# Neighbour sums turned around onto halves of TensorE's columns

### Which function is being tuned?

```python
# layer 0
aggregated = x @ W_obj + b_obj + A.T @ (x @ W_nobj + b_nobj) + r @ W_rel + b_rel
scores     = ((x @ Wa_w[:d]) + (r @ Wa_w[d:]).T + Wa_b) * A
attention  = softmax(scores, axis=1)
attn_agg   = einsum('ij,ik->ik', attention, aggregated)
x1 = layernorm(x + x @ W_skip + b_skip + attn_agg)
# layer 1: each row weighs its last 100 neighbours by powers of 1/2, by rank from the end
rank = cumsum(A != 0, axis=1); deg = rank[:, -1:]; k = minimum(deg, 100)
pos  = rank - (deg - k)
w    = (A != 0) * where(pos > 0, 0.5 ** (k - pos), 0)
out  = layernorm(x1 + w @ (x1 @ W1) + b1)
```

### What was edited?

The sums of the first pass change sides: a `y` part of 64 columns is now the weights, and 512 columns of the adjacency stream through; two such matmuls use the left and the right half of the array's columns and write partitions 0 to 63 and 64 to 127 of `acc[q]`. The order within a unit changes to one row tile at a time. The score matmuls are split into two halves of 64 columns as well. `acc[q]` now holds sums transposed, so it is copied to SBUF (`turned`), by ScalarE for q = 3 and 2 and by VectorE for q = 1 and 0, transposed back by TensorE in four 128 x 128 pieces, and then added by `combine`.

```diff
             def save_acc(q):                                  # ScalarE
+                act.wait_ge(unit_read, GROUPS * UNITS - q)
+                nc.scalar.activation(acc_copy(q), acc[q][:, :], ACT.Copy).then_inc(acc_saved, 1)
...
                     for t in range(GT):
                         exps(g, q, t)
+                        if (g, t) == (GROUPS - 1, 1) and q in (1, 2):
+                            save_acc(q + 1)
...
             def combine(q):                                   # VectorE
-                dve.wait_ge(unit_read, GROUPS * UNITS - q)
+                dve.wait_ge(acc_turned, UNITS - q)
...
-            unit(g + 1, 2, extra=chain([None], combines([3])))
+            unit(g + 1, 2, extra=chain([None] * 3, combines([3])))
             unit(g + 1, 1, extra=chain(sum_batch(0), sum_batch(1)))
             unit(g + 1, 0)
             late_max(FIRST_TILES - 1)
-            for _ in chain(paced(share_a(1)), combines([2, 1, 0])):
+            for _ in paced(share_a(1)):
                 pass
-            jobs = []
+            save_acc(1)
+            save_acc(0)
+            combine(2)
+            jobs = [combines([1])]                             # and combines([0]) at j == 2
...
-                for b in range(QB):                            # TensorE, a unit
-                    if b % 2 == 0:
-                        t = b // 2
...
-                        for h in range(2):
-                            last = mm(zb[n % 2][:, h * ZC:(h + 1) * ZC], z_rows[:, row * P:(row + 1) * P], z_cols[:, unit_cols(q, h * ZC, ZC)],
-                                      start=True, stop=True)
-                        last.then_inc(z_ready, 1)
-                    for t in range(GT):
-                        row = (GROUPS - 1 - g) * GT + t
-                        for k in range(3):
-                            last = mm(acc[q][:, b * D:(b + 1) * D], upper(unit_area(g, q)[:, t, b * P:(b + 1) * P]), parts[:, row + 1, k * D:(k + 1) * D],
-                                      start=g == 0 and b == 0 and t == 0 and k == 0, stop=True, skip_group_check=True)
+                for t in range(GT):
...
+                    for h in range(2):
+                        for half in (0, P // 2):
+                            last = mm(zb[n % 2][half:half + P // 2, h * ZC:(h + 1) * ZC], z_rows[:, row * P + half:row * P + half + P // 2],
+                                      z_cols[:, unit_cols(q, h * ZC, ZC)], start=True, stop=True, skip_group_check=True)
+                    last.then_inc(z_ready, 1)
+                    for k in range(3):
+                        for h in range(2):
+                            last = mm(acc[q][h * D:(h + 1) * D, :], parts[:, row + 1, k * D:(k + 1) * D], upper(unit_area(g, q)[:, t, h * ZC:(h + 1) * ZC]),
+                                      start=g == 0 and t == 0 and k == 0, stop=True, skip_group_check=True)
                 last.then_inc(unit_read, 1)
+            def turn(q):
+                pe.wait_ge(acc_saved, UNITS - q)
+                for i in range(0, ZC, P):
+                    last = nc.tensor.transpose(acc[q][:, i:i + P], acc_copy(q)[:, i:i + P], identf[:, :])
+                last.then_inc(acc_turned, 1)
             for g in range(GROUPS):
                 for q in reversed(range(UNITS)):
                     unit(g, q)
+                    if g == GROUPS - 1 and q in (1, 2):
+                        turn(q + 1)
...
                 count(2 * j + 1)
+                if j in (1, 3):
+                    turn(1 if j == 1 else 0)
```

More of the change, by code:

```diff
@@ L133, in build @@
         rest = sb("rest", [P, BT, D], fp32)
+        turned = sb("turned", [P, 2, ZC], fp32)
         identf = sb("identf", [P, P], fp32)
@@ L170, in build @@
         max_ready, late_max_ready = sem("max_ready"), sem("late_max_ready")
-        unit_read, acc_added = sem("unit_read"), sem("acc_added")
+        unit_read, acc_saved, acc_turned, acc_added = sem("unit_read"), sem("acc_saved"), sem("acc_turned"), sem("acc_added")
         share_in, share_out = sem("share_in"), sem("share_out")
@@ L237, in panel, with acc_copy @@
             return area_a[:, t, unit_cols(UNITS - 1 - u)]
+        def acc_copy(q):
+            return turned[:, q % 2, :]
         def sums_of(m):
@@ L463, in exps, with save_acc @@
                                      accum_out=sums[:, g * GT + t, q:q + 1]).then_inc(exped, 1)
+            def save_acc(q):
+                act.wait_ge(unit_read, GROUPS * UNITS - q)
+                nc.scalar.activation(acc_copy(q), acc[q][:, :], ACT.Copy).then_inc(acc_saved, 1)
             def share_exp(part):
@@ L642, in polish, with save_acc @@
                 nc.vector.scalar_tensor_tensor(inv, half, 1.5, inv, ALU.add, ALU.mult).then_inc(done, 1)
+            def save_acc(q):
+                dve.wait_ge(unit_read, GROUPS * UNITS - q)
+                dve.wait_ge(acc_turned, UNITS - q - 2)
+                return nc.vector.tensor_copy(acc_copy(q), acc[q][:, :]).then_inc(acc_saved, 1)
             def combine(q):
                 rows = slice(q * QB, (q + 1) * QB)
-                dve.wait_ge(unit_read, GROUPS * UNITS - q)
+                dve.wait_ge(acc_turned, UNITS - q)
                 dve.wait_ge(biased, GROUPS)
-                return nc.vector.tensor_tensor(agg[:, rows, :], acc[q][:, :].rearrange("p (t d) -> p t d", d=D), agg[:, rows, :],
-                                               ALU.add).then_inc(acc_added, 1)
+                kept = agg[:, rows, :].rearrange("p (h t) d -> p h t d", h=2)
+                return nc.vector.tensor_tensor(kept, acc[q][:, :].rearrange("p (t h d) -> p h t d", h=2, d=D), kept, ALU.add).then_inc(acc_added, 1)
             def combines(panels):
@@ L733, in _ @@
                         jobs.append(keep_x1(b))
+                if j == 2:
+                    jobs.append(combines([0]))
                 if j == 30:
@@ L798, in unit @@
                     pe.wait_ge(y_split, g + 1)
-                for b in range(QB):
-                    if b % 2 == 0:
-                        t = b // 2
-                        n = u * GT + t
-                        row = (GROUPS - 1 - g) * GT + t
-                        if n >= 2:
-                            pe.wait_ge(scored, n - 1)
-                        for h in range(2):
-                            last = mm(zb[n % 2][:, h * ZC:(h + 1) * ZC], z_rows[:, row * P:(row + 1) * P], z_cols[:, unit_cols(q, h * ZC, ZC)],
-                                      start=True, stop=True)
-                        last.then_inc(z_ready, 1)
-                    if g == 0 and b == 0:
+                for t in range(GT):
+                    n = u * GT + t
+                    row = (GROUPS - 1 - g) * GT + t
+                    if n >= 2:
+                        pe.wait_ge(scored, n - 1)
+                    for h in range(2):
[3 more added lines that the diff above has]
+                    last.then_inc(z_ready, 1)
+                    if g == 0 and t == 0:
```

### What does the profiler show before the change?

The page is one execution under the profiler, slowest core; times in us unless marked ns, Lnnn a source line. Parts: engine busy times, 40 slices in busy tenths (PEclk is TensorE's granted clock), DMA queues, the critical chain, the costliest instruction groups (busy, mean ns, idle before and its releaser), DMA issues.

```text
span 373.8 us, 12457 instructions
## 1 busy us (share of the span) xinstructions
PE 334.4 (89%) x4936; PEld 218.4 (58%) x4936; DVE 292.0 (78%) x544; ACT 324.2 (87%) x554; POOL 140.4 (38%) x295
## 2 busy tenths in 40 slices
PE   3998989999989899998859999999999999999970
PEld 3976767677767676766634544444445555555440
DVE  3777989899989899998975788777767676665475
ACT  1668888999898989897897999999999999999861
POOL 5715558511111111111780474647372907000042
PEclk9999999999999999999998999999999999999995
DMA  7999899999999999999999999999999999999213
GB/s 272 416 408 407 302 364 369 412 408 408 406 409 405 408 405 408 408 407 409 407 406 409 409 407 408 409 406 408 408 409 408 405 410 407 407 408 323 78 30 84
DMA packets 40745, 139.02 MB, mean 372 GB/s; under 512 B 6896, under 2 KB 7280, under 8 KB 40688
## 3 DMA queue, kind: packets, MB, share of 16 engines
q1 hardware_dynamic: 40400, 138.00, 94.1%
q10 hardware_dynamic: 288, 0.23, 0.2%
HBM read 137.17 MB, written 1.05 MB: 370 GB/s over the span
## 4 chain that ended last, share of the span: by engine, by line
PE 68%; DMA 15%; DVE 7%; issue 6%; ACT 4%; SPq 0%; DVEq 0%; ACTq 0%
PE acc L817 22%; PE acc L851 15%; PE zb L807 14%; PE zb L835 12%; DMA ahead<-in_adj_t 9%; DMA area_a<-in_adj_t 4%; PE zb L777 4%; DVE scores L601 2%; ACT scores L461 2%; ACT area_z L499 1%; DMA ahead<-in_xr_t 1%; PE zb L867 1%; PE acc L764 1%; DVE ahead L725 1%; DVE ln L634 1%
## 5 line engine op out<-in xcount | busy, mean ns | idle before, releaser
L499 ACT ACTIVATE area_z<-zb,floor 128x512 uint16<-128x512 f32 x264 | 158.2, 715 | 6.4 <-PE zb L835 5.8
L461 ACT ACTIVATE scores<-scores,negmax 128x1024 f32<-128x1024 f32 x128 | 146.4, 1145 | 17.6 <-POOL negmax L362 13.7
L601 DVE CUSTOM_DVE_ANT_0 scores<-area_a,zb 128x1024 f32<-128x1024 f32 x120 | 140.0, 1217 | 11.8 <-PE zb L807 9.0
L817 PEld LDWEIGHTS acc<-parts,area_a 128*128 128x128 bf16 x2880 | 101.4, 98 | 41.0 <-issue 13.0
L817 PE MATMUL acc<-parts,area_a 128*128 128x64 bf16 x2880 | 107.1, 193 | 10.9 <-issue 10.6
L851 PE MATMUL acc<-area_z,parts 128*64 128x512 bf16 x792 | 109.4, 380 | 0.2 <-ACT area_z L499 0.2
L807 PE MATMUL zb<-area_z 128*128 128x512 bf16 x256 | 76.5, 380 | 2.4 <-DVE top L601 1.7
L725 DVE COPY ahead<-area_z 1x1024 uint16<-1x1024 uint16 x64 | 48.9, 769 | 28.1 <-ACT area_z L499 16.3
L725 DVE COPY area_a<-area_z 1x1024 uint16<-1x1024 uint16 x64 | 50.3, 787 | 22.3 <-DMA area_a<-in_adj_t 13.5
L851 PEld LDWEIGHTS acc<-area_z,parts 128*64 128x64 bf16 x792 | 48.7, 109 | 30.3 <-ACT area_z L499 2.4
L362 POOL TENSOR_SCALAR negmax<-top 128x1 f32<-128x1 f32 x116 | 24.2, 209 | 109.1 <-DVE top L601 109.1
(11 more groups left out here) (96 smaller groups left out, 226.2 us busy)
## 6 DMA issues: line engine op xcount, KB each, us to landing
area_a<-in_adj SPq DMA_DIRECT2D x30, 2048.0 KB, 12.6
ahead<-in_adj_t SPq DMA_DIRECT2D x64, 512.0 KB, 15.7
area_a<-in_adj_t SPq DMA_DIRECT2D x64, 512.0 KB, 15.6
ahead<-in_adj SPq DMA_DIRECT2D x2, 2048.0 KB, 15.6
ahead<-in_xr_t SPq DMA_DIRECT2D x4, 512.0 KB, 7.5
out<-rows_kept SPq DMA_DIRECT2D x4, 256.0 KB, 2.6
ahead<-in_adj_t SPq DMA_DIRECT2D x4, 128.0 KB, 15.6
vecs<-in_vecs ACTq DMA_DIRECT2D x1, 161.0 KB, 2.7
```

The lines of the kernel that those rows point to most:

```text
L461: nc.scalar.activation(scores[:, n % SC, :], scores[:, n % SC, :], ACT.Exp, bias=negmax[:, g * GT + t, q:q + 1], accum_out=sums[:, g * GT ...
L499: nc.scalar.activation(weights[:, n % RING, :], vb[n % 3], ACT.Relu, bias=floor[:, first:first + 1]).then_inc(w_made, 1)
L601: nc.vector.tensor_tensor_reduce(out=scores[:, n % SC, :], in0=unit_area(g, q)[:, t, :], in1=zb[n % 2][:, :], scale=1.0, scalar=-3.0e38, o ...
L817: last = mm(acc[q][:, b * D:(b + 1) * D], upper(unit_area(g, q)[:, t, b * P:(b + 1) * P]), parts[:, row + 1, k * D:(k + 1) * D], start=g = ...
```

### What were the times without the change?

| what | value |
|---|---|
| median of 3 runs | 375.09 us (374.84 to 375.47) |
| profiled execution | 375.58 us, span 373.8 us |
| TensorE matmul busy | 334.4 us (89%) |
| ScalarE busy | 324.2 us (87%) |
| VectorE busy | 292.0 us (78%) |
| GpSimd busy | 140.4 us (38%) |
| DMA | 139.02 MB, mean 372 GB/s |
| instructions | 12457 |

### Faster or slower?

Faster: a run takes 0.76% less time than it did.

The changed kernel takes 372.06 us (370.56 to 373.02, eight runs), the kernel before 374.96 us (373.24 to 376.09, eight runs beside it); the ratio is 0.9924, 95% interval 0.9903 to 0.9945. The profiled execution of the changed kernel took 371.91 us, its span is 369.9 us against 373.8 us.

A forecast was written before the change was run, and what follows sets the result against it. The prediction took transfers to bound the kernel where the change acts, engines close behind. Less fetch traffic (0.9 us) and earlier freed buffers (0.6 us) took 375.1 to 373.6 us, range 371.4 to 375.9.

The forecast's parts named there:

- What bounds the kernel: Where the change acts: transfers bound it, full at 403 GB/s from 60 to 90 us; a step can't come faster than 1.30 us.
- other engines: From 60 to 90 us, the engines besides DMA: each said to be busy 28.0 to 28.5 of 30 us.
- The array time: First-pass steps: TensorE gains about 0.03 us each, 3.8 us in all, in a pass where it waits for data anyway.
- The fetch traffic: Instruction fetches, 2.6 us of the DMA engines' span: with 4,096 of 12,457 instructions gone, about 0.9 us comes back.
- The opening: 36 to 60 us: transfers at 342 GB/s for want of freed buffers lose 3.6 us; 0.6 us of it counted as gain.
- a quicker first unit: In the opening: it frees buffers sooner, the reason given for the 0.6 us counted there.
- The sum: Whole kernel: 375.1 - 0.9 - 0.6 = 373.6 us.
- The late combine and the copies: Turn to second pass: combine 2 x 1.30 us late, two ScalarE copies; 4 us not won back gives 378 us; slower 0.16.

### Why was the prediction right, and where its sizes were off?

The main cause of the gain is that TensorE has 2,048 matmuls and as many weight loads fewer in the first pass, and with them fewer pauses, read here as waits for instructions: marked "issue" before the sums from 60 to 180 us, they came to 8.7 us before and to none after. Shown by a kernel that changed nothing but this: the old layout with one matmul of 210 columns in place of three of 64 took 371.81 us, ratio 0.9923, where the whole change took 372.06 us, ratio 0.9924. And the changed kernel with its sums cut into four pieces each, so that the instructions are back, took 380.12 us. In the old layout (adjacency tiles as weights) with wide sums, the last transfer that the end hangs on landed at 340.7 us instead of 345.1, and the span of the profiled execution was 4.4 us shorter: the gain went through the transfers.

- **What bounds the kernel.** The prediction said that the transfers bound it, with the engines close behind, and that TensorE waits for data in the first pass anyway. The first part held from 60 us on: 403 to 408 GB/s before, 408 to 409 after. The second did not hold for the kernel before: from 60 to 180 us its TensorE has no wait for a transfer, and 8.7 us of pauses in which it waits for nothing that the profile shows. Only with fewer instructions did it wait for data, 7.4 us before matmuls and 16.3 us before the weight loads of the scores. (The prediction's "other engines" at 28.0 to 28.5 of 30 us leave out GpSimd, which was busy for 12.99.)
- **The array time.** The prediction put the gain of TensorE at 0.03 us a step and let it count for nothing at the end. That was right: the old layout with wide sums has a step of 1.16 us, 0.03 us longer than before, and gains just as much. In the changed kernel VectorE sets the opening's pace of 1.14 us.
- **The fetch traffic.** Forecast at 0.9 us; the instruction queue fell from 0.7% to 0.4% of the span, 1.1 us, or 0.7 us by its bytes. The size was right; that this time reaches the end was not shown apart from the pauses.
- **The opening.** This is the term that was mis-sized: forecast 0.6 us, read from the profiles 2.7 us (342 to 388 GB/s from 36 to 60 us). The prediction saw that buffers come free too late there, but gave "a quicker first unit" as the reason and looked only at the matmuls' pace. It had not looked for pauses inside the groups of sums: four of 0.25 to 1.09 us, 3.0 us together, from 23 to 62 us. With the instructions put back in the first two of eight row groups alone, the stretch fell to 354 GB/s and the time rose to 374.80 us, as pauses in the opening demand; the second pass started 2.35 us later there too, so the whole rise need not come from the opening.
- **The sum.** Forecast 1.5 us of gain; the medians give 374.96 - 372.06 = 2.9 us. The two terms as measured make 2.7 + 0.7 to 1.1 = 3.4 to 3.8 us; the spans of the two profiled executions differ by 3.9 us. That 373.6 us came within 1.5 us of the measured time is in part luck: the place of the gain was right, but the pauses behind it were not in the sum.
- **The late combine and the copies.** The prediction gave the turn to the second pass 4 us of delay as the way to a slower kernel, and expected it to be won back. (It put a ScalarE copy at about 0.7 us; the two took 0.57 and 0.58 us.) The delay is larger: the old layout with wide sums starts its second pass at 186.19 us, the changed kernel at 193.23 us, 7.0 us later, though both came through the first pass with the same transfers. It cost next to nothing at the end, because in its second pass VectorE waits 27 us for transfers in the first of the two (16.4 and 10.7 us from 200 to 340 us) and only 0.9 us in the second. The first of these two rows is of the old layout with wide sums, the second of the changed kernel:

```profile
186.19 2.40 ACT L500 ACTIVATE area_z<-zb,floor 128x512 uint16<-128x512 f32 x4
```

```profile
193.23 2.39 ACT L510 ACTIVATE area_z<-zb,floor 128x512 uint16<-128x512 f32 x4
```

- **What that leaves.** The reserve is nearly spent. With the instructions put back in the last six row groups alone, the changed kernel started its second pass at 197.57 us and took 376.35 us, more than the kernel before.

What stays open: how the gain divides between the opening and the rest. Wide sums in the first two groups alone gave 372.43 us and in the last six alone 372.49 us, and the second had 378 GB/s in an opening whose instructions were unchanged. With wide sums in the first two groups alone, the rest of the pass kept its instructions and its fetches, yet paused for 1.2 us from 60 to 180 us where the kernel before paused for 8.7; why a fetch goes without a pause in one execution and not in another is not shown. That the pauses are waits for instruction blocks is read from their spacing (252 instructions), from the packets of the instruction queue, which start 2.25 to 2.65 us before TensorE goes on, and from what removes them; no run changed the fetching by itself. That the same opening pauses for more or less from one execution to the next would explain the spread of the kernel before (372.23 to 377.00 us in 29 runs), but is only argued.

### What carries over to other kernels?

Where many short matmuls run beside full transfers, count the instructions of TensorE as well as its columns: 4,096 fewer in the first pass gave 0.8%, while an array step 0.03 us longer cost nothing. Look in the timeline for idle time marked "issue" in the middle of a group whose operands are there; a sum over the groups hides it. When a change adds work at the turn between two stages, see how long the next stage waits for its data anyway: that is the reserve, and once it is spent the next microsecond counts.

### What had not been expected of the hardware

TensorE stood still with nothing to wait for that the profile shows, read here as its instruction supply falling behind: in the kernel before, pauses of 0.25 to 1.4 us, 6 to 7 us apart at 52 instructions a step, with DMA engines busy for 0.92 to 1.03 of the time. There, from 23 to 172 us, TensorE went on 2.25 to 2.65 us after each 16 KB packet had started on the instruction queue.

A second effect shows at the turn, in the changed kernel's timeline of TensorE:

```profile
172.78 0.66 PE L845 MATMUL acc<-identf,turned 128*128 128x128 f32 x4 [1.62 <-ACT turned L472]
...
178.47 0.84 PE L837 MATMUL acc<-area_a,parts 128*64 128x512 bf16 x6
181.90 1.12 PE L845 MATMUL acc<-identf,turned 128*128 128x128 f32 x4 [2.59 <-ACT turned L472]
...
183.80 1.49 PE L837 MATMUL acc<-area_a,parts 128*64 128x512 bf16 x6
```

TensorE idled for 1.62, 1.13 and 2.59 us between 170 and 182 us, most of it for ScalarE's copies of the sums. After the last of these gaps four transposes took 1.12 us instead of 0.66, and six sums 1.49 instead of 0.84. The granted clock from 180 to 200 us was 0.70, against 0.91 in the kernel before: from 182 to 188 us it was 0.50. By 189 us the six sums took 0.86 us again. What lowers the clock is not shown; in the kernel before it was 0.50 too, from 196 to 198 us. The same stretch in the kernel before:

```profile
180.00:200.00 20.00, 15.41 (x231) 9.52 (x230) 16.41 (x40) 18.50 (x33) 13.25 (x26) 0.91 1.02 406
```
